# Layer 1 of a graph kernel: another order of turning, mixing and copying within a tile of rows

## The edit

ScalarE's order within a tile's period: copies are taken in pairs (2 and 3, 4 and 5, 6 and 7), exponentials 2 and 3 come behind copy 7, bend comes right behind exponential 3, and count 1 behind bend. TensorE turns the two runs of a piece and then mixes both, where mixing was two runs behind turning. VectorE does threshold pass 3 before open_columns of piece 1, and open_columns of piece 2 before close_columns of piece 1.

```diff
--- before.py
+++ after.py
@@ -593,30 +593,25 @@
                     exps(t, par, 0)
                 if old:
                     take_turned(t - 1, 2)
-                if cur:
-                    exps(t, par, 1)
-                if old:
                     take_turned(t - 1, 3)
                 if old >= 2:
                     elu(t - 2)
                 if cur:
-                    exps(t, par, 2)
+                    exps(t, par, 1)
                 if old:
                     take_turned(t - 1, 4)
+                    take_turned(t - 1, 5)
                 if new:
                     count(t + 1, 1 - par, 0)
                 if old:
-                    take_turned(t - 1, 5)
+                    take_turned(t - 1, 6)
+                    take_turned(t - 1, 7)
                 if cur:
+                    exps(t, par, 2)
                     exps(t, par, 3)
-                if old:
-                    take_turned(t - 1, 6)
-                if new:
-                    count(t + 1, 1 - par, 1)
-                if old:
-                    take_turned(t - 1, 7)
                 if new:
                     bend(t + 1, 1 - par)
+                    count(t + 1, 1 - par, 1)
                     count(t + 1, 1 - par, 2)
 
             for k in range(3):
@@ -813,11 +808,11 @@
             with pe.Fori(0, NT // 2) as i:
                 for par in range(2):
                     t = 2 * i + par
-                    for j in range(RUNS + 2):
-                        if j < RUNS:
+                    for k in range(PIECES):
+                        for j in range(HALF * k, HALF * (k + 1)):
                             turn(t, par, j)
-                        if j >= 2:
-                            mix(t, par, j - 2)
+                        for j in range(HALF * k, HALF * (k + 1)):
+                            mix(t, par, j)
 
 
         @block.vector
@@ -1191,19 +1186,20 @@
                     threshold(t - 1, prev, 2)
                 if new:
                     close_columns(t + 1, prev, 0)
-                    open_columns(t + 1, prev, 1)
                 if out_of:
                     finish(t - 2, 3, par)
                 if old:
                     threshold(t - 1, prev, 3)
+                if new:
+                    open_columns(t + 1, prev, 1)
                 if out_of:
                     finish(t - 2, 4, par)
                 if new:
-                    close_columns(t + 1, prev, 1)
+                    open_columns(t + 1, prev, 2)
                 if out_of:
                     finish(t - 2, 5, par)
                 if new:
-                    open_columns(t + 1, prev, 2)
+                    close_columns(t + 1, prev, 1)
                 if out_of:
                     finish(t - 2, 6, par)
                 if new:
```

## The program it belongs to

```
# adj: 8192 x 8192, few neighbours per row; x: 8192 x 128
x = layernorm(x + L0(x, adj))              # L0: largest feature among the neighbours
x = layernorm(x + L1(x, W, a, adj, 8192))

def L1(input, W, a, adj, M):
    h = input @ W
    e = leaky_relu((h @ a_src)[:, None] + (h @ a_dst)[None, :], 0.2)
    valid = (adj > 0) & (h.sum(axis=1) != 0)[None, :]
    att = softmax(where(valid, e, -1e9), axis=1); att = where(valid, att, 0)
    L = valid.sum(axis=1); top = att.max(axis=1)
    attention = where(att >= 1e-4, att, 0) * L[:, None]
    attention = where((top > 1e-4)[:, None], attention, 0)
    return elu(h + attention @ h)
```

## Where the time went without the edit

| what | value |
|---|---|
| time, median of 3 runs | 6734.8 us (6734.39 to 6735.8) |
| the profiled execution, its time / its span | 6733.89 us / 6732.2 us |
| busy share of the span: PE / DVE / ACT | 86% / 90% / 73% |
| exps (L572), mean of one | 1999 ns |
| count (L565), mean of one | 2009 ns |
| copy of a turned run (L579), mean of one | 1028 ns, idle before 255.7 us in all, most of it for PE's L809 |
| threshold pass (L1123), mean of one | 2346 ns |
| 5100 to 6700 us (layer 1): PE / DVE / ACT busy of 1600 us, granted clock | 1260.13 / 1524.76 / 1317.23 us, 0.89 |

### Profiler output for the unedited kernel

One profiled execution on the slowest core, in us unless ns is written; L12 is line 12 of the kernel. 1 busy time (PEld: TensorE's weight loads), 2 busy tenths in 40 slices (PEclk: granted clock), 3 DMA queues, 4 the chain that ended last, 5 costly groups with the idle time before them and its releaser, 6 DMA issues.

```text
span 6732.2 us, 124150 instructions
## 1 busy us (share of the span) xinstructions
PE 5782.1 (86%) x34108; PEld 3508.1 (52%) x34583; DVE 6092.4 (90%) x7121; ACT 4911.3 (73%) x7980; POOL 5.8 (0%) x34
## 2 busy tenths in 40 slices
PE   4999989999999999999999999985577777777777
PEld 2444434444444444444444444443577777777776
DVE  7999989999999999999999999983999999999997
ACT  6777767767777776777777767662788888888886
POOL 0000000000000000000000000000000000000000
PEclk9999999999999999999999999997788888888888
DMA  4333333333333333333333333321222222222212
GB/s 104 103 95 94 98 82 98 93 91 92 95 92 95 95 93 92 104 95 93 99 95 98 93 92 98 91 78 52 69 69 69 69 68 69 66 71 64 73 62 66
DMA packets 311456, 574.54 MB, mean 85 GB/s; under 512 B 35346, under 2 KB 169190, under 8 KB 310518
## 3 DMA queue, kind: packets, MB, share of 16 engines
q1 hardware_dynamic: 301988, 561.01, 29.5%
q10 hardware_dynamic: 8658, 4.23, 0.3%
HBM read 422.60 MB, written 141.43 MB: 84 GB/s over the span
## 4 chain that ended last, share of the span: by engine, by line
PE 64%; DVE 16%; issue 12%; ACT 5%; DVEq 2%; ACTq 0%; DMA 0%; SPq 0%; another core or an unknown queue 0%
PE ps L667 42%; PE ps L809 10%; DVE best L898 6%; PE ps L801 6%; PE ps L650 3%; PE ps L659 3%; DVE best L915 3%; DVE wts L1123 2%; ACT wts L559 2%; ACT wT L579 2%; ACT pen L565 1%; DVEq L258 0%; DVE sel_all L887 0%; DVEq L964 0%; DVE best L906 0%
## 5 line engine op out<-in xcount | busy, mean ns | idle before, releaser
L667 PE MATMUL ps<-sel_all,parts 128*128 128x512 bf16 x15136 | 3687.0, 382 | 152.9 <-DVE best L898 100.1
L898 DVE TENSOR_TENSOR best<-best,ps 128x1024 f32<-128x1024 f32 x2048 | 2481.2, 1217 | 147.7 <-PE ps L667 123.4
L667 PEld LDWEIGHTS ps<-sel_all,parts 128*128 128x128 bf16 x15600 | 1461.9, 98 | 1806.7 <-DVE best L898 258.4
L440 ACT ACTIVATE code<-ps 128x512 bf16<-128x512 f32 x1050 | 624.1, 594 | 1097.5 <-PE ps L659 999.8
L809 PE MATMUL ps<-hid,wT 128*128 128x128 f32 x8192 | 1086.7, 292 | 43.6 <-ACT wT L579 43.6
L809 PEld LDWEIGHTS ps<-hid,wT 128*128 128x128 f32 x8192 | 1048.7, 208 | 55.4 <-ACT wT L579 55.4
L801 PE MATMUL ps<-identf,wts 128*128 128x128 f32 x4096 | 580.8, 292 | 432.8 <-DVE wts L1123 432.8
L887 DVE TENSOR_SCALAR sel_all<-code,cap_k 128x2560 bf16<-128x2560 bf16 x833 | 734.7, 882 | 59.6 <-DVE best L915 42.9
L801 PEld LDWEIGHTS ps<-identf,wts 128*128 128x128 f32 x4096 | 506.0, 152 | 447.9 <-DVE wts L1123 388.4
L441 ACT ACTIVATE sel_all<-ps,edge 128x512 bf16<-128x512 f32 x1050 | 714.2, 680 | 0.0
L579 ACT ACTIVATE wT<-ps 128x1024 f32<-128x1024 f32 x512 | 518.1, 1028 | 255.7 <-PE ps L809 251.4
(11 more groups left out here) (136 smaller groups left out, 2799.3 us busy)
## 6 DMA issues: line engine op xcount, KB each, us to landing
adj_i<-in_adj SPq DMA_DIRECT2D x848, 317.5 KB, 3.3
pen_scratch<-pen_o SPq DMA_DIRECT2D x844, 158.8 KB, 3.3
pen<-pen_scratch SPq DMA_DIRECT2D x256, 512.0 KB, 4.3
m_x<-in_x SPq DMA_DIRECT2D x16, 256.0 KB, 2.7
dcol<-d_scratch SPq DMA_DIRECT2D x1, 4096.0 KB, 12.3
out_x<-x_all SPq DMA_DIRECT2D x4, 1024.0 KB, 7.5
x_all<-in_x ACTq DMA_DIRECT2D x13, 280.0 KB, 5.2
counts<-code SPq DMA_DIRECT2D x209, 5.0 KB
```

The lines of the kernel that those rows point to most:

```text
L440: act.activation(code[:, three_apart[g], q, :], ps_c[:, :], ACT.Copy).then_inc(code_ready, 1)
L667: last = pe.matmul(dst, parts[:, part, blk, :], picked, start=(part == 0), stop=(part == 2))
L898: dve.tensor_tensor(acc, acc, got, ALU.max).then_inc(pair_kept[p], 1)
```

## A guess before measuring

A loop through count 1, piece 3's penalty load and subtraction, TensorE and ScalarE's copies was to bound the tile: 10.5 + 21.5 = 32.0 us against 30.73, 75 us over about 62 tiles; 6808 us, range 6765 to 6870.

## Measured

The edit cost 1.6% of the run time.

| | before | after |
|---|---|---|
| time, median | 6735.3 us (6734.39 to 6737.81, 4 runs) | 6844.27 us (6842.35 to 6845.16, 4 runs) |
| ratio, 95% interval | 1 | 1.0161 (1.0145 to 1.0176) |
| span of the profiled execution | 6732.2 us | 6843.1 us |
| 5200 to 6500 us: granted clock | 0.89 | 0.91 |
| a tile of layer 1, mean | 30.73 us | 32.43 us |

The mean tile after is (6730.15 - 4751.69) / 61, between two starts of VectorE's L1059 that lie 61 tiles apart.

What follows compares the result with a forecast made beforehand.

Steps and rivals of the forecast that it cites:

- The gap ahead of piece 3's logits: VectorE's idle gap of 0.92 us before L1064, waiting for ScalarE's bend; it should close with bend right behind the last exponential.
- The first half of the loop: From the start of the last exponential through bend, count 1 and the penalty load to piece 3's subtraction: 10.5 us.
- The way back: From piece 3's subtraction through threshold pass, exponential, ScalarE's copies 2, 4, 6 and TensorE to the last exponential: 21.5 us.
- the tile of 32.0 us times 62: Loop of 10.5 + 21.5 us against 30.73 us: 1.2 us more over about 62 full tiles, 75 us.
- A lower clock: TensorE's granted clock, if lower within the loop, would lengthen it by up to a microsecond a tile; upper end covers it.
- TensorE has slack: Reading of the profile before the change: TensorE has room, while VectorE is nearly full; no size given.
- forecast floor of 29.8 us: Time a layer 1 tile needs for VectorE's passes alone, were nothing else moved: 30.73 - 0.92 us.
- The strongest way to the other side: Early load or overlapped TensorE chain, VectorE never waits at L1074: 29.8 us a tile, about 6680 us; faster had chance 0.10.

Runs made afterwards that it cites:

- run 2: Not a follow-up kernel: the third of the runs, numbered from 0, that TensorE turns and mixes in each tile, two to a piece; ScalarE copies it once turned.

## Looking back

### Why the prediction was right in direction and too low in size

The kernel took 6844.27 us where 6735.3 us was before; forecast were 6808 us, 6765 to 6870, with a chance of 0.86 of slower.

**The cause is the load of piece 3's penalty, put into a loop by ScalarE's new order.** Pieces 1 and 3 share a penalty buffer, so the load waits for count 1. The change put count 1 behind exponentials 2 and 3 and bend, at the end of ScalarE's period, and the subtraction of piece 3 then waited 2.93 us for the transfer. That subtraction leads to the threshold passes, the turned runs, the copies and back to the last exponential. With the same orders on all engines, but pieces 0 and 3 sharing the buffer instead, the kernel took 6698.44 us: the late load costs 146 us. With count 1 ahead of bend again it took 6744.79 us, and with ScalarE's whole order put back 6654.9 us. So ScalarE's order loses 189 us in all, of which 43.5 us do not need the load. Part of these shows as VectorE waiting for the last exponential, 22.1 us in all between 5200 and 6500 us. The place of the count is not enough by itself: with TensorE's new order and only count 1 moved behind bend the kernel took 6730.84 us, 67 us more than without that move.

**The gap ahead of piece 3's logits would close: right.** It was 0.92 us and is gone, but it was worth nothing, since the wait came back at the next pass of VectorE.

**The first half of the loop, 10.5 us from exponential 3 to the subtraction: right.** It took 10.21 us; the load landed in 3.82 us on the chain of waits, where the median 4.3 us was used.

**The way back, 21.5 us: short by 0.4 us.** It took 21.93 us; copies 2, 4 and 6 stood 5.88 and 5.91 us apart, where 5.7 us was reckoned. The tile read so took 32.14 us against 32.0 forecast.

**The term that was mis-sized is the tile of 32.0 us times 62.** The mean was 32.43 us, and 62 x (32.43 - 30.73) = 105 of the 109 us. Most tiles, 49 of 61, took 32.27 us in the mean: 62 x (32.27 - 30.73) = 95 us. The other 12 took 33.09 us, and they add the last 10 us. Against them the forecast had 75 us. By its own figures it should have been 62 x (32.0 - 30.73) = 79 us, so 4 us were lost in rounding the difference to 1.2 us.

**A lower clock was put into the upper end of the range and not into the sum.** In the longer tiles that were read, 16 turns of TensorE took 3.31 to 3.57 us, against 1.97 us in the others; over one such stretch the granted clock was 0.56. That the clock makes these tiles longer is read from the trace; no run held the clock up with the rest unchanged. On the whole the clock rose a little with the change, from 0.89 to 0.91, as the prediction held possible. The Trainium skill, "TensorE: Matmul & The Clock Gate", section "What's actually happening", says that "the default state is throttled, and activity releases the throttle". The trace agrees in part: all 8 slow stretches between 5200 and 6540 us stood behind 2.44 to 2.85 us of idle time, but 9 others stood behind as much, 2.44 to 3.07 us, and ran at 1.97 us. What parts the two stays open.

**"TensorE has slack" was wrong as a reading, though it did not change the forecast.** Its busy time left room, but the place of its mixes was what set the 30.73 us before. There, in each tile the ScalarE copy of run 2 waited up to 3.8 us for the mixing of run 0, which TensorE had behind the turning of run 2 and so behind a threshold pass. With TensorE's new order alone the kernel took 6663.88 us: a tile of 29.60 us, VectorE busy for 1290.74 of 1300 us, and the granted clock at 1.00 instead of 0.89. The forecast floor of 29.8 us by VectorE's passes was about right; what it had missed is that TensorE's part of the change reaches it by itself. How much of this gain is the freed copy and how much the higher clock, no run tells apart. With TensorE's old order put back under ScalarE's new one the kernel took 7116.53 us, when some 6700 us was expected from the assumption that mixing later leaves the copies alone. So the change is a gain of 71 us from TensorE's order, next to nothing from VectorE's on top of it (9 us, within the runs' uncertainty), and a loss of 189 us from ScalarE's on top of both. The order of this sum matters: under ScalarE's new order TensorE's is worth 7116.53 - 6844.27 = 272 us.

**The strongest way to the other side, about 6680 us if VectorE never waited for the load,** did not come about. Once the load was out of the loop the kernel took 6698.44 us, 18 us more than that.

### What to carry to other kernels

When instructions of one engine are reordered, list for each moved one what it frees, not only what it makes: here a count that nobody needs soon was the release of a buffer, and its place decided when a DMA could start. Follow such a release through the transfer and round to where it comes from; if the way round is longer than the busiest engine's period, it sets the pace. And judge the parts of a combined change one by one: this one held a gain of 1% and a loss of nearly 3% in the same diff. The parts need not add up either, as a part can be worth several times as much beside another one as alone.

### What the runs showed of the hardware

The granted clock followed the longest single wait of TensorE more than its idle time in all. Between 5200 and 6500 us the longest waits of its turns for a threshold pass, and the granted clock, were:

| kernel | longest wait | TensorE busy of 1300 us | granted clock |
|---|---|---|---|
| TensorE's old order under ScalarE's new one | 7.4 us | 907.22 us | 0.80 |
| before | 6.0 us | 1020.25 us | 0.89 |
| after | 3.9 us | 1007.44 us | 0.91 |
| after, pieces 0 and 3 sharing a buffer | 3.9 us | 1065.13 us | 0.91 |
| TensorE's new order, count 1 behind bend | 2.7 us | 1003.42 us | 0.98 |
| TensorE's new order alone | 1.4 us | 1035.23 us | 1.00 |

The fourth row has the most busy time and a low clock, the fifth less busy time than the kernel before and a high one. Busy time itself grows when the clock is low, so it is no clean measure of the work, and no run changed the waits alone. The Trainium skill, "TensorE: Matmul & The Clock Gate", section "HAM oscillation — how this bites in real kernels", tells of a kernel whose waits for DMA threw it back to the half clock once in every K-tile. In the 7116.53 us kernel a threshold pass stands in the DMA's place, with a wait of 6.83 us in the tile shown; there, 8 turns behind the wait took 1.97 us and the next 8 took 1.04 us.
